# Attention with a quantized output layer: the last group's softmax sums read from SBUF, and their reciprocals placed elsewhere

### What is the reference?

```python
x = L0_attn_x
a = layernorm(x)
q, k, v = heads(a @ Wq), heads(a @ Wk), heads(a @ Wv)
scores = einsum('bhqd,bhkd->bhqk', q, k) * 16 ** -0.5      # causal mask
out = softmax(scores) @ v
x = x + merge(out) @ Wo + bo
h = layernorm(x)                                           # then int8 by row and by column
x = x + (int8(h) @ int8(rhs)) * row_scale * column_scale
```

### What does the change do?

SyncE reads a piece's sums straight from row 16 of each head in `ust`, with four small DMAs, as soon as the piece is staged, and only then stores the piece. For pieces 0 and 1 that, the inverses' store and the load of the last group follow one another in periods 7 and 11, ahead of the period's store and loads; before, they stood in periods 8 to 10 and 11 to 12, behind them. In every period the store now comes ahead of the loads. Pieces 2 and 3 are handled ahead of the store of period 14; before, behind the store of period 13. VectorE takes the reciprocals of pieces 0 and 1 in periods 7 and 11 after the scaled results; before, in periods 9 and 12 at the period's start.

```diff
-            def last_sums(i):
-
-                cols, n, at = piece_of(i)
-                sp.wait_ge(u_stored[i % 2], (ITS - 1) * 32 + 16 * (i // 2 + 1))
-                sp.dma_start(lsums[:, at], u_d[(ITS - 1) * G:, DH, cols].rearrange("h (a n) -> h a n", n=n)
-                             ).then_inc(lsums_in[i % 2], 16)
+            def last_results(i):
+
+                sp.wait_ge(u_staged, (ITS - 1) * NCH + i + 1)
+                _, n, at = piece_of(i)
+                for h in range(G):
+                    row = slice(32 * h + DH, 32 * h + DH + 1)
+                    sp.dma_start(lsums[h * (P // G):(h + 1) * (P // G), at], ust[i % 2][row, :]
+                                 .rearrange("o (a n) -> o a n", n=n)).then_inc(lsums_in[i % 2], 16)
+                store_results(ITS - 1, i)
...
             def last_group(i):
 
                 sp.wait_ge(lr_stored, 16 * (i + 1))
+                sp.wait_ge(u_stored[i % 2], (ITS - 1) * 32 + 16 * (i // 2 + 1))
+                sp.wait_ge(oT_ready, NC - NCH + i - 3)
                 load_heads(sp, F, u_d, r_d, NC - NCH + i, KC - 1, P // DH - G, G)
 
             for p in range(1, PERIODS):
                 if p == 4:
                     inverses_from(ITS - 2)
+                if p in (7, 11):
+                    last_results(p // 11)
+                    last_inverses(p // 11)
+                    last_group(p // 11)
+                if p == 14:
+                    for i in (2, 3):
+                        last_results(i)
+                    for i in (2, 3):
+                        last_inverses(i)
+                        last_group(i)
+                if 0 <= p - DELAY - 1 < NC:
+                    store(p - DELAY - 1)
                 if 4 <= p + 3 < NC:
                     if p + 3 == NC - NCH:
                         sp.wait_ge(r_stored, (ITS - 1) * 16)
                     load(p + 3)
-                if p in (9, 12):
-                    last_inverses(p // 12)
-                if p in (10, 12):
-                    last_group(p // 12)
-                if 0 <= p - DELAY - 1 < NC:
-                    store(p - DELAY - 1)
-                if p in (8, 11):
-                    store_results(ITS - 1, p // 11)
-                    last_sums(p // 11)
-                if p == 13:
-                    for i in (2, 3):
-                        store_results(ITS - 1, i)
-                        last_sums(i)
-                    for i in (2, 3):
-                        last_inverses(i)
-                        last_group(i)
...
             def last_invert(i):
                 _, _, at = piece_of(i)
-                dve.wait_ge(lsums_in[i % 2], 16 * (i // 2 + 1))
+                dve.wait_ge(lsums_in[i % 2], 16 * G * (i // 2 + 1))
                 nc.vector.reciprocal(linv[:, at], lsums[:, at]).then_inc(linv_ready, 1)
...
             for p in range(1, PERIODS):
                 if p > UNDER:
                     take_integers(p)
-                if p in (2, 9, 12):
-                    if p == 2:
-                        invert(ITS - 2)
-                    else:
-                        last_invert(p // 12)
+                if p == 2:
+                    invert(ITS - 2)
                 if p == UNDER:
                     last_invert(2)
...
                 if p <= UNDER:
                     take_integers(p)
+                if p in (7, 11):
+                    last_invert(p // 11)
                 if 0 <= p - 2 < NC:
                     integers(p - 2)
```

### Where does the old version spend its time?

One profiled execution on the slowest core, in us unless ns is written; L12 is line 12 of the kernel. 1 busy time (PEld: TensorE's weight loads), 2 busy tenths in 40 slices (PEclk: granted clock), 3 DMA queues, 4 the chain that ended last, 5 costly groups with the idle time before them and its releaser, 6 DMA issues.

```text
span 1775.8 us, 39707 instructions
## 1 busy us (share of the span) xinstructions
PE 1628.2 (92%) x16319; PEld 616.2 (35%) x16319; DVE 1532.0 (86%) x1825; ACT 1374.1 (77%) x2622; POOL 312.8 (18%) x366
## 2 busy tenths in 40 slices
PE   6999989999999999999999999999999999897854
PEld 3455443333333333333333333333333333343433
DVE  4677769999999999898989899999999999577767
ACT  2333349898888988888889898989898988797652
POOL 5333300111111111111110101010101111333331
PEclk9999999999999999999999999999999999999876
DMA  3443310101010111111111111110101150255422
GB/s 111 136 136 120 109 61 16 48 17 47 17 48 25 40 32 33 33 32 33 32 33 40 37 35 38 27 46 18 48 17 47 52 138 25 57 154 161 141 75 77
DMA packets 103256, 106.13 MB, mean 60 GB/s; under 512 B 19872, under 2 KB 86692, under 8 KB 103076
## 3 DMA queue, kind: packets, MB, share of 16 engines
q1 hardware_dynamic: 103076, 103.60, 20.0%
HBM read 60.56 MB, written 42.47 MB: 58 GB/s over the span
## 4 chain that ended last, share of the span: by engine, by line
PE 38%; DVE 34%; ACT 7%; DMA 3%; issue 2%; POOL 1%; SPq 0%; ACTq 0%; DVEq 0%; POOLq 0%
DVE pmax L400 29%; PE psum L1054 15%; PE psum L1034 9%; PE psum L308 6%; ACT prob L1217 6%; PE psum L322 2%; PE psum L327 2%; DVE pblk L400 2%; PE psum L1091 2%; DMA unnormalised<-ust 1%; DMA f_rs<-inverse_sums 1%; DVE V L1323 1%; ACT L1217 1%; ACT L1189 1%; PE psum L1115 0%
## 5 line engine op out<-in xcount | busy, mean ns | idle before, releaser
L1217 ACT ACTIVATE prob<-psum 128x512 f32<-128x512 f32 (+1 forms) x2304 | 1193.8, 573 | 184.3 <-PE psum L1034 153.0
L400 DVE TENSOR_REDUCE pmax<-psum 128x2 f32<-128x1024 f32 (+1 forms) x960 | 1107.5, 1217 | 70.4 <-PE psum L308 33.4
L1054 PE MATMUL psum<-prob,V 128*32 128x256 f32 x8704 | 697.2, 392 | 0.0
L1034 PE MATMUL psum<-Q,K 50*128 50x512 f16 (+3 forms) x2560 | 433.8, 351 | 40.7 <-ACT prob L1217 33.8
L1262 POOL TENSOR_SCALAR_AFFINE_SELECT prob<-prob 128x512 f32<-128x512 f32 x256 | 159.6, 635 | 1199.5 <-ACT prob L1217 1199.4
L308 PE MATMUL psum<-K,Q 48*128 48x512 f16 x1536 | 293.3, 385 | 17.5 <-DVE pmax L400 17.5
L1054 PEld LDWEIGHTS psum<-prob,V 128*32 128x32 f32 x8704 | 171.8, 108 | 280.0 <-issue 218.7
L1034 PEld LDWEIGHTS psum<-Q,K 50*128 50x128 f16 x2560 | 119.1, 93 | 256.9 <-ACT prob L1217 205.5
L308 PEld LDWEIGHTS psum<-K,Q 48*128 48x128 f16 x1536 | 71.1, 92 | 311.8 <-DVE pmax L400 170.4
L400 DVE TENSOR_REDUCE pblk<-psum 128x8 f32<-128x1024 f32 x128 | 152.6, 1217 | 2.3 <-PE psum L327 1.3
L327 PE MATMUL psum<-K,Q 48*128 48x512 f16 (+3 forms) x1024 | 126.2, 299 | 0.0
(11 more groups left out here) (107 smaller groups left out, 736.0 us busy)
## 6 DMA issues: line engine op xcount, KB each, us to landing
f_x<-in_L_attn_x SPq DMA_DIRECT2D x32, 512.0 KB, 3.7
unnormalised<-ust SPq DMA_DIRECT2D x64, 256.0 KB, 2.9
q_parts<-part SPq DMA_DIRECT2D x64, 128.0 KB
k_parts<-part SPq DMA_DIRECT2D x64, 128.0 KB
Q<-q_parts SPq DMA_DIRECT2D x128, 64.0 KB, 2.3
K<-k_parts SPq DMA_DIRECT2D x128, 64.0 KB, 2.1
out<-V SPq DMA_DIRECT2D x16, 512.0 KB, 4.0
f_us<-unnormalised SPq DMA_DIRECT2D x28, 256.0 KB
```

The costliest lines, as they stand in the source:

```text
L400: nc.vector.tensor_reduce(to, of, axis=AX.X, op=ALU.max).then_inc(M.mx_free, 1)
L1034: m = nc.tensor.matmul(PS[:, SB + (i + half) % RING, at:at + n], K[it % 2][rows, pair, kb * P:(kb + 1) * P], Q[it % 2][rows, pair, (c + 1) ...
L1054: m = nc.tensor.matmul(PS[32 * h:32 * h + 32, UB, to:to + n], V[:, it // NG * NT + kb, col:col + 32], prob[(it * NSTEP + k) % PRING][:, h, ...
L1217: nc.scalar.activation(prob[g % PRING][:, h, 0:n], PS[:, SB + i % RING, 0:n], ACT.Exp, scale=by).then_inc(exp_done, 1)
```

### How long did it take before?

| | us |
|---|---|
| three runs, median (lowest to highest) | 1775.91 (1774.0 to 1779.29) |
| the profiled execution | 1777.6, span 1775.8 |
| PE busy | 1628.2 (92%) |
| DVE (VectorE) busy | 1532.0 (86%) |
| ACT (ScalarE) busy | 1374.1 (77%) |
| POOL (GpSimd) busy | 312.8 (18%) |
| chain that ended last, by engine | PE 38%, DVE 34%, ACT 7%, DMA 3% |

### What happened to the run time?

Change in run time: -0.49%.

| | before | after |
|---|---|---|
| median of four runs each, us | 1776.48 | 1767.96 |
| ratio, 95% interval | | 0.9951 (0.9937 to 0.9965) |
| span of the profiled execution, us | 1775.8 | 1766.9 |

The change makes the kernel faster, by 0.49% or 8.5 us. The forecast had the direction, but more than twice the gain.

The account below looks back on a forecast made before the run. Bound by three ScalarE stops, 22.6 us, waiting on TensorE behind output projections. Shrinking them to 1 us or so each gives 22.6 - 3 = 19.6 us, less 0.5 at the end: 1776 - 19 = 1757 us, range 1749 to 1769.

Parts of the forecast that it names:

- the second stop: ScalarE idle 5.97 us in the last iteration's output phase, put down to the sums' round trip for the chunk staged at 1667.7.
- what bounds the stretch: From 1623 us ScalarE idles 6.80, 5.97 and 9.86 us, 22.6 in sum, for scores TensorE can't issue behind an output projection.
- the term for the first two stops: ScalarE's idle times of 6.80 and 5.97 us, from the sums' round trip, shrink to 1 us or so each.
- the four reads (at most 2.1 us each) have part of a period to land: VectorE takes the sums after its scaled results, so SyncE's four direct reads, at most 2.1 us each, have time to land.
- the third stop: ScalarE's 9.86 us idle time, at the end of the group's path (inverses' load of 5.96 us), shrinks to 1 us or so.
- The other side: Loads arrive too late for GpSimd's product in periods 8 to 13, some 4 us each: about 1782 us; chance of slower 0.04.
- The end: Pieces 2 and 3 pay eight issues on SyncE in place of two, against the sums' shorter way: 0.5 us taken back.

### Why the direction was right and the size wrong

**The main cause of the measured gain.** The last attention iteration gives four results in turn, pieces 0 to 3, and the output phase beside it waits for the inverse softmax sums of each. Before, the inverses' store of piece 1 stood behind a period's five loads in SyncE's order. It took 8.63 us to land, the load of the inverses another 5.96 us, and GpSimd, TensorE and in the end ScalarE waited, ScalarE for 9.86 us. After the change this stop is 1.52 us, 8.3 us less. The stretch that holds it and the second stop is 8.9 us shorter, as much as the whole profiled execution; the small changes elsewhere cancel.

The order of these transfers alone is shown to be about half of it. In the kernel before, with nothing but piece 1's inverses and last load put ahead of that one period's loads, the stop was 5.2 us and that stretch 3.9 us shorter. The time fell by 6.8 us, ratio 0.9957 (0.9941 to 0.9972), against 0.9951 for the whole change, but only 3.9 of the 6.4 us by which its profiled execution is shorter lie in this stretch, so that the two ratios agree is partly chance. The other half of the stop went only with the new places and the direct read together: the new places without the direct read left 4.9 us of it. What in the timing does this is argued from the trace below and not shown.

**Right: what bounds the stretch.** The forecast said that three stops of ScalarE, 22.6 us in sum, came from the round trip of the last group's sums and inverses, and could be won back. The trace and the runs bear this out. With the whole change and each period's loads ahead of its store again, the ratio was 0.9912 (0.9891 to 0.9932), some 15.6 us (1777.95 x 0.0088).

**Wrong: the term for the first two stops.** The forecast put them at 1 us each after the change. They measured 8.8 and 5.1 us, against 6.80 and 5.97 before: 11.9 us more than forecast, where the whole miss is 10.5 us (19 forecast, 8.5 measured). The step that failed is "the four reads (at most 2.1 us each) have part of a period to land". It took the 2.1 us from a read that SyncE had issued only after the store ahead of it had landed, so with the queue all but empty. The same change moved each period's loads behind its store, and so put the five loads of period 6 immediately ahead of the reads of period 7: the loads' issue ends at 1609.2 and the first read's begins at 1609.5. The reads, 2 KB each, landed in 6.5 us in the median, and in 1.7 us once the loads were ahead of the store again, 8.5 us earlier. That VectorE's place for the reciprocals turns this into time is shown by the run that moved them 7 us of work later: both waits vanished although its first reads still took 5.6 us, and 18 us were won against the kernel before, ratio 0.9898 (0.9881 to 0.9916).

The Trainium skill, "DMA: Bandwidth & Descriptors", section "Queues, rings and completion order", says that on each DMA engine the descriptors of one queue are consumed in ring order, though completion is not strictly so. The trace agrees: a 2 KB read took 6.5 us behind a period's loads and 1.7 us when these had left 8.5 us earlier.

**Right in part: the third stop.** The forecast took it to about 1 us; it is 1.52 us. It credited this to the earlier place, "two or three periods", and the direct read together; for piece 1 the place is one period earlier (12 to 11). With the earlier places but the sums still read back from DRAM, stops of 1.30 and 3.59 us were left there, and a gain of only 0.18% (0.9982, 0.9973 to 0.9992), so the direct read does carry a part. VectorE's wait ahead of piece 1's reciprocals is 2.2 us shorter with it. The parts don't add: the one reordering in the kernel before gains 0.43%, the new places alone 0.18%, the whole change 0.49%.

**The other side did not come.** The forecast's way to a slower kernel was that loads behind the stores and reciprocals come too late for GpSimd's product. They do come last: GpSimd stood idle for 5.28 and 5.03 us ahead of two products after the change, with a load as what ended the wait, but before the change it had stood idle ahead of the first of these as long (5.55 us), for TensorE. It stood idle for 11.57 us once where the reciprocals were moved later still, in the kernel with the lowest median of all. In that last case ScalarE's next stop behind it was 1.28 us, as at the same place in the kernel before, so GpSimd's idle time did not reach it.

**The end.** The forecast took 0.5 us back for eight issues instead of two. From the copy of piece 2 to the end it was 60.0 us before and 59.6 us after: about 0.3 us won where 0.5 us were to be lost. Either is small beside the miss.

**Left open.** With each period's loads ahead of its store, the wait for piece 1's sums was gone and yet the stretch from piece 1 to 2 shrank by 0.6 us only against the changed kernel; another stop of 1.80 + 3.38 us took its place. What it hangs on is read from the trace, as below, and was not tried.

### What carries over to other kernels?

Here a small transfer on the critical path cost what stood ahead of it in its queue (6.5 us), and not what it took alone (1.7 us). Before crediting 2 us, list what the same engine issues in the few microseconds before it. When a change moves two things in one order, check what the second move puts ahead of the first. Moving the consumer behind independent work (here 7 us of it) won as much as making the data early: 0.9898 against 0.9912.

### What did the runs show of the hardware?

Some of VectorE's instructions between SBUF tiles stretch while GpSimd works. In the changed kernel with each period's loads ahead of its store, VectorE's and GpSimd's timelines at 1675 to 1684 us:

```profile
1676.35 2.79 POOL L1238 TENSOR_TENSOR V<-V 128x1024 f32<-128x1024 f32 x1
1676.96 2.73 DVE L1370 TENSOR_SCALAR V<-V 128x1024 bf16<-128x1024 f32 x1
...
1679.81 3.74 DVE L1347 TENSOR_SCALAR V<-V,f_rstd 128x256 f32<-128x256 f32 x4
...
1680.68 2.39 POOL L1234 TENSOR_TENSOR V<-f_us,f_rs 128x1024 f32<-128x1024 f32 x1
```

The conversion (L1370) takes 0.69 us in undisturbed periods and 2.73 us here, ending 0.5 us after GpSimd's addition; the four normalising instructions (L1347) take 1.38 us elsewhere and 3.74 us beside the product. Together that is 4.4 us on VectorE in one period. Not all of VectorE's work stretches: its batch-norm statistics (L1331) took the usual 1.40 us in the changed kernel while GpSimd's product ran from 1610.37 to 1612.74 us.

The conversion takes 2.7 us at this place in the kernels before and after too. What differs is the normalising. It took 1.70 us in the changed kernel, where a stop of 1.52 us follows, and 3.74 to 3.85 us in each of the four other kernels that were tried, where a stop of 1.30 to 1.80 us and one of 2.96 to 3.59 us follow. It depends on the moment whether the two engines' instructions fall on each other. That may be why the direct read, 2.2 us at VectorE's wait, was worth 5.6 us in the stretch from piece 1 to 2, and why the 5.8 us wait that vanished with the loads ahead of the store was worth 0.6 us there. The Trainium skill, "SBUF — State Buffer", section "SBUF: two separate sides", says that VectorE in some of its modes and GpSimd take turns at a shared port pair, each for a whole instruction. The trace agrees with the 2.73 against 0.69 us. No run here changed this overlap alone, so that it causes the remaining stop is argued from the trace and not shown.

A stop also costs TensorE its clock. TensorE's timeline in the changed kernel, around the first stop:

```profile
1620.06 1.13 PE L1092 MATMUL psum<-f_wo,V 128*128 128x256 f32 x4
...
1629.17 0.58 PE L1090 MATMUL psum<-f_bo,f_ones 3*128 3x512 bf16 x1 [6.10 <-DVE V L1324]
1629.67 2.07 PE L1092 MATMUL psum<-f_wo,V 128*128 128x256 f32 x4
```

TensorE stood idle for 6.10 us. The granted clock was 1.00 from 1618 to 1624 us, and 0.50, the 1.2 GHz level, from 1629 to 1632 us; the output projection's four matmuls (L1092) took 2.07 us in place of 1.13 us. With each period's loads ahead of its store, where this stop is gone, the granted clock stayed at 1.00 from 1612 to 1636 us and each projection in that stretch took 1.13 us. So a wait that goes takes with it the slower work behind it, here 0.9 us on one projection alone.
